# Chased scatters: GpSimd waits for a round's landing after it has issued the next round

## The chip, the cores and the metric

The kernel runs on one core of one Trainium2 chip. The metric is the device time of one execution in microseconds. Three runs of the kernel before took 3984.89 to 3989.91 us, with a median of 3987.77 us.

## The reference

The reference is a stack of four graph layers over 50000 nodes of 128 features, all with the same 25000 edges, which are sorted by their destination. Ahead of each layer the rows are normalised and cut at zero, and each layer's output is added to its input:

```python
h = relu(layernorm(x)); x = x + relational(h, 8 matrices, src, dst, edge_type)   # layer 0
h = relu(layernorm(x)); x = x + attention(h, q, k, v, src, dst)                  # layer 1
h = relu(layernorm(x)); x = x + two_sage_layers(h, src, dst)                     # layer 2
h = relu(layernorm(x)); x = x + gcn(h, src, dst)                                 # layer 3
```

Each of them has the same skeleton: gather the rows of the edges' sources, work on them, add up the messages that share a destination, and combine the sum of a node with a product of the node's own row. In layer 2 this happens twice (`mean @ W_neigh.T + x @ W_self.T + bias`, then a layernorm).

## The kernel before

The five passes are called phases: REL, ATT, SAGE0, SAGE1 and GCN. Each has an edge phase and after it a node phase.

In the edge phase, 196 tiles of 128 edges pass in 49 rounds of four tiles. GpSimd gathers the source rows with indirect DMAs (L732); the other engines normalise them and form running sums along the sorted edges, so that the last edge of a destination holds that destination's whole sum. In SAGE0, SAGE1 and GCN these sums stay in SBUF, in the tile `parked`. The list `last_i` holds for each edge either the row of its destination, when it is the last edge of it, or a row beyond the bound, which the DMA leaves out. So two rounds never write the same row.

In the node phase, 50000 rows pass in 98 groups of 512 nodes. SyncE issues the bulk transfers of a group from an order written out by hand: the load of the node's rows (`load_x`, L616), the load of the sums (`load_s`, L635), in SAGE1 a second load of rows (`load_x2`, L644), and the store of a finished group (`store`, L656). `run_steps` issues for each turn these stages with fixed lags: `load_x` of group g, `load_s` of group g-2 (SAGE1: g-3), `load_x2` of g-5, `store` of g-9 (SAGE1: 10, GCN: 7). The tile `ring` has 16 slots of a group each for all of them. ScalarE normalises a group (L1027) and takes the transposed rows (L1041); TensorE transposes (L1279), adds the bias (L1296), multiplies (L1303) and, where the sum is added on it, L1306; VectorE adds the sum, takes statistics and writes the row. All engines walk over the groups in a fixed order with fixed lags.

The scatter of `parked` into the DRAM table `sums` lies in the node phase of SAGE0, SAGE1 and GCN, and the node phase chases it. GpSimd has gathered the last round, waits until the rows were taken, and then runs over the 49 rounds with `scatter_parked` (wait for the round's tiles in `parked`, then four indirect DMAs, L764, each adding 16 to the semaphore `scattered[r % 2]`) and `round_landed` (wait for that semaphore at the value of round r, then add 1 to `rounds_landed`, L757). SyncE reads for each group from `due_i` how many rounds must have landed before the group's 512 sums are complete, and waits for `rounds_landed` ahead of the load (L634). As the edges are sorted, a round covers about two groups. GpSimd's next work is the first gather of the next phase, which waits for all stores of this one.

The edge phase of REL scatters too, in another way: `scatter` (L749) is a stage of the same loop as the gathers and has no wait for a landing.

Of the kernel before, what the change touches and what calls it, by code (L numbers as in the profile page):

```python
# [79 lines left out]
def run_steps(eng, stages, total, unroll, ahead=0, behind=0):  # L80

    deepest = max(lag for _, lag in stages)
    low = -(-(deepest + behind) // unroll) * unroll
    high = (total - 1 - ahead) // unroll * unroll

    def turn(it, i=None):
        for stage, lag in stages:
            if i is not None:  # L90
                stage(Step(i, unroll, it - lag))
            elif 0 <= it - lag < total:
                stage(Step(None, 1, it - lag))

    for it in range(low):
        turn(it)
    with eng.Fori(low // unroll, high // unroll) as i:
        for u in range(unroll):
            turn(u, i)
    for it in range(high, total + deepest):  # L100
        turn(it)


def gnn_stack_kernel(nc, x, src, dst, edge_type, w_rel, w_loop, b_loop, w_q, w_k, w_v,
# [26 lines left out]
    ROUNDS = TILES // TPR  # L131
# [29 lines left out]
    with ctx:  # L161
# [265 lines left out]
        def gate(eng):  # L427

            eng.sem_inc(s_gate, 1)

        def parity_first(phase, b):

            return phase * (ROUNDS // 2 + 1 - b)

        def seg_index(phase):
            return SEG_PHASES.index(phase)
# [7 lines left out]
        def normalised_before(phase):  # L444

            return [REL, SAGE0, GCN].index(phase) * ROUNDS
# [5 lines left out]
        def parked_before(phase):  # L452

            return CHASED.index(phase) * ROUNDS
# [221 lines left out]
        def _(pool):  # L676
# [33 lines left out]
            for phase in range(5):  # L710
# [7 lines left out]
                def gather(r, tiles=range(TPR)):  # L718
                    b = r.mod(GOT)
                    landed = gathered_c[b]  # L720
                    if tiles[0] == 0:

                        pool.wait_ge(gidx_ready.sem, gidx_ready.after(r, phase * ROUNDS))
                        if phase == ATT:
                            pool.wait_ge(a_h.sem, a_h.before(r, GOT))
                        elif phase == SAGE1:
                            pool.wait_ge(turned.sem, turned.before(r, GOT, seg_index(phase) * ROUNDS))
                        else:
                            pool.wait_ge(h_ready.sem, h_ready.before(r, GOT, normalised_before(phase)))
                        gate(pool)  # L730
                    for j in tiles:
                        pool.indirect_dma_start(  # L732
                            out=got[:, b, j, 0:width], out_offset=None, in_=table[:, :],
                            in_offset=bass.IndirectOffsetOnAxis(ap=gidx[:, b, j:j + 1], axis=0),
                            bounds_check=bound, oob_is_err=False).then_inc(landed.sem, 16)
# [18 lines left out]
                def round_landed(r):  # L754
                    b = r % 2
                    pool.wait_ge(scattered[b].sem, (parity_first(seg_index(phase), b) + r // 2 + 1) * 16 * TPR)
                    pool.sem_inc(rounds_landed.sem, 1)  # L757

                def scatter_parked(r):
                    pool.wait_ge(parked_ready.sem, parked_before(phase) + r + 1)  # L760
                    gate(pool)
                    for j in range(TPR):
                        t = r * TPR + j
                        pool.indirect_dma_start(  # L764
                            out=sums[:, :], out_offset=bass.IndirectOffsetOnAxis(ap=last_i[:, t:t + 1], axis=0),
                            in_=parked[:, t, :], in_offset=None,
                            bounds_check=bound, oob_is_err=False).then_inc(scattered[r % 2].sem, 16)

                def add_pair(r, q):
                    b = r.mod(DEEP)  # L770
                    if q == 0:
                        pool.wait_ge(sidx_ready.sem, sidx_ready.after(r, phase * ROUNDS))

                    pool.wait_ge(a_out.sem, a_out.after(r, 0, 2 * q + 2))
                    wait_landed(pool, a_acc, a_acc.after(r, 0, 32 * q))
                    gate(pool)
                    for j in (2 * q, 2 * q + 1):
                        pool.indirect_dma_start(  # L778
                            out=attsums[:, :], out_offset=bass.IndirectOffsetOnAxis(ap=sidx[:, b, j:j + 1], axis=0),
                            in_=att_out[:, b, j, :], in_offset=None, bounds_check=top, oob_is_err=True,  # L780
                            compute_op=ALU.add).then_inc(a_acc.sem, 16)

                if phase == ATT:

                    nc.gpsimd.memset(earlier[:, :, :], 1.0).then_inc(s_earlier, 1)
                    pool.wait_ge(s_earlier, 1)
                    nc.gpsimd.affine_select(out=earlier[:, :, :], in_=earlier[:, :, :], compare_op=ALU.is_gt, fill=0.0,
                                            base=0, pattern=[[P, 2], [-1, 2 * P]], channel_multiplier=1)\
                        .then_inc(s_earlier, 1)
                    run_steps(pool, [(lambda r: gather(r, range(0, 2)), 0), (lambda r: add_pair(r, 0), 4),  # L790
                                     (lambda r: gather(r, range(2, 4)), 0), (lambda r: add_pair(r, 1), 4)],
                              ROUNDS, GOT, behind=GOT)
                elif phase == REL:

                    run_steps(pool, [(gather, 0), (scatter, 5)], ROUNDS, GOT, behind=GOT)
                else:

                    run_steps(pool, [(gather, 0)], ROUNDS, GOT, behind=GOT)
                    if phase == SAGE1:
                        pool.wait_ge(turned.sem, turned.credit + (seg_index(phase) + 1) * ROUNDS)  # L800
                    else:
                        pool.wait_ge(h_ready.sem, h_ready.credit + normalised_before(phase) + ROUNDS)
                    gate(pool)
                    for r in range(ROUNDS):
                        scatter_parked(r)
                        round_landed(r)

                def fetch_dst(r):

# [1091 lines left out]
```

## Time and profile before

| | |
|---|---|
| median of three runs | 3987.77 us |
| the profiled execution, and its span | 3989.55 us, 3987.8 us |
| TensorE busy | 2607.0 us (65%) |
| VectorE busy | 2485.5 us (62%) |
| GpSimd busy | 2469.2 us (62%) |
| ScalarE busy | 1729.7 us (43%) |
| DMA | 638.48 MB, 160 GB/s over the span |
| edge phase, node phase of SAGE0 | about 1900 to 2132 us, 2132 to 2548 us |
| of SAGE1 | about 2548 to 2815 us, 2815 to 3300 us |
| of GCN | about 3580 us begins the last node phase, which ends the kernel |

The times in a row are microseconds from the start of the span unless it says ns. A row of the chain of waits says by which operation, engine and line the way to the end of the span is filled; a row of a group says how often an instruction ran, its mean, and what ended the idle time before it; a row of the timeline begins with the start and the length, and has in brackets at its end how long the engine was idle before it and what ended that. SPq is SyncE's sequencer, which issues DMAs; DMA share is the mean busy share of the 16 DMA engines; PEclk is the granted share of TensorE's full clock.

### The profile page before, as it was taken

The numbers are of one execution on the slowest core, as the hardware profiler recorded it, in microseconds if no ns is written. First come the engines' busy times: TensorE is split into PE (matmuls) and PEld (weight loads), VectorE is DVE, ScalarE is ACT, GpSimd is POOL, SyncE is SP. The second block draws the span as 40 slices with busy tenths as digits, with TensorE's granted clock in tenths as the row PEclk, the third lists the DMA queues.
The fourth block names the chain that finished last, engine by engine and source line by source line (L and its number), as shares of the span: only waits on it lengthen the run. The fifth ranks groups of instructions, "written<-read, shape, count | busy, mean of one in ns | idle before, by whom it ended". The sixth has DMA issues, their size and how long they took to land.

```text
span 3987.8 us, 66355 instructions
## 1 busy us (share of the span) xinstructions
PE 2607.0 (65%) x14044; PEld 2073.0 (52%) x14044; DVE 2485.5 (62%) x10828; ACT 1729.7 (43%) x4561; POOL 2469.2 (62%) x2378
## 2 busy tenths in 40 slices
PE   6888878884656665000998777566776774666666
PEld 3444447664555554000886555455665663556666
DVE  6777768884545454687666655444556565556666
ACT  2333337774444443011445555311344444555555
POOL 5777736667888887445776555577534445764443
PEclk9999989997777777555666776555778875559988
DMA  7355548883333333897224766422577773226766
GB/s 276 109 199 213 193 135 255 265 268 80 42 41 41 41 41 34 263 311 244 52 52 133 222 221 219 153 52 52 187 228 238 227 245 89 52 56 215 227 215 214
DMA packets 328229, 638.48 MB, mean 160 GB/s; under 512 B 61072, under 2 KB 89776, under 8 KB 321992
## 3 DMA queue, kind: packets, MB, share of 16 engines
q1 hardware_dynamic: 233406, 501.99, 38.4%
q0 software_dynamic: 90944, 133.85, 15.3%
q10 hardware_dynamic: 3786, 1.65, 0.2%
q8 instruction: 27, 0.44, 0.0%
q14 instruction: 66, 0.54, 0.0%
HBM read 371.35 MB, written 277.50 MB: 163 GB/s over the span
## 4 chain that ended last, share of the span: by engine, by line
DMA 18%; POOL 18%; issue 15%; DVE 5%; ACT 1%; PE 1%; POOLq 0%; DVEq 0%; SPq 0%; ACTq 0%
DMA sums<-parked,last_i 14%; POOL sums L764 11%; POOL got L732 7%; DMA got<-rowsg,gidx 2%; DVE out_stats L1691 2%; DMA got<-rows,gidx 1%; PE bank L1163 1%; DVE out_mv L1698 1%; ACT out_sd L1066 1%; DVE n_t L1791 1%; ACT e_h L901 1%; DVE e_stats L1473 0%; DVE den L1783 0%; DMA rows<-ring 0%; DMA ring<-sums 0%
## 5 line engine op out<-in xcount | busy, mean ns | idle before, releaser
L764 POOL DMA_INDIRECT sums<-parked,last_i x588 | 601.2, 1023 | 679.7 <-DMA sums<-parked,last_i 512.8
L732 POOL DMA_INDIRECT got<-rows,gidx x588 | 602.1, 1024 | 214.0 <-issue 169.3
L1027 ACT ACTIVATE n_h<-ring 128x128 f32<-128x128 f32 x1176 | 483.3, 482 | 219.0 <-DVE ring L1747 137.8
L1306 PE MATMUL bank<-ring,ident 128*128 128x128 f32 x2352 | 513.7, 305 | 0.0
L1303 PE MATMUL bank<-w_t,n_ht 128*128 128x128 f32 x1568 | 363.6, 359 | 134.5 <-DMA ring<-sums 134.2
L1279 PE MATMUL bank<-ident,n_h 128*128 128x128 f32 x1176 | 226.0, 324 | 309.2 <-ACT n_h L1027 289.3
L1173 PE MATMUL bank<-parked 128*128 128x512 f32 x784 | 375.6, 623 | 75.5 <-DVE parked L1565 72.5
L1306 PEld LDWEIGHTS bank<-ring,ident 128*128 128x128 f32 x2352 | 415.5, 221 | 0.0
L1163 PE MATMUL bank<-ident,e_h 128*128 128x128 f32 x588 | 138.5, 380 | 395.6 <-ACT e_h L901 394.0
L1303 PEld LDWEIGHTS bank<-w_t,n_ht 128*128 128x128 f32 x1568 | 293.0, 255 | 199.6 <-DMA ring<-sums 163.1
L778 POOL DMA_INDIRECT attsums<-ring,sidx x196 | 312.7, 1596 | 79.8 <-issue 64.7
L1279 PEld LDWEIGHTS bank<-ident,n_h 128*128 128x128 f32 x1176 | 151.8, 162 | 356.9 <-ACT n_h L1027 337.9
L1457 DVE COPY gidx<-src_i 128x4 int32 (+1 forms) x225 | 42.0, 187 | 457.0 <-DMA got<-rows,gidx 212.8
L1163 PEld LDWEIGHTS bank<-ident,e_h 128*128 128x128 f32 x588 | 94.6, 191 | 443.0 <-ACT e_h L901 365.2
L901 ACT ACTIVATE e_h<-got 128x128 f32<-128x128 f32 x588 | 242.1, 483 | 157.8 <-DMA got<-rows,gidx 94.3
L820 POOL DMA_INDIRECT got<-rows,didx x196 | 196.5, 1003 | 150.3 <-SPq L663 85.2
L1173 PEld LDWEIGHTS bank<-parked 128*128 128x128 f32 x784 | 147.0, 197 | 239.8 <-issue 161.9
L1041 ACT ACTIVATE n_ht<-bank 128x512 f32<-128x512 f32 x294 | 175.5, 597 | 208.1 <-PE bank L1279 206.6
L1691 DVE BATCH_NORM_STATS2 in_stats<-ring 128x6 f32<-128x128 f32 x784 | 167.8, 277 | 140.2 <-DMA ring<-rows 130.9
L1243 PE MATMUL bank<-ident,e_h 128*128 128x128 f32 x392 | 83.1, 350 | 254.3 <-ACT e_h L967 254.3
L749 POOL DMA_INDIRECT sums<-psum_out,sidx x196 | 193.1, 985 | 87.2 <-issue 58.3
L732 POOL DMA_INDIRECT got<-in_x_dram,gidx x196 | 200.1, 1021 | 73.2 <-issue 55.1
(190 smaller groups left out, 6660.2 us busy)
## 6 DMA issues: line engine op xcount, KB each, us to landing
ring<-sums SPq DMA_DIRECT2D x392, 264.0 KB, 3.1
ring<-rows SPq DMA_DIRECT2D x392, 264.0 KB, 3.9
rows<-ring SPq DMA_DIRECT2D x294, 264.0 KB, 3.5
ring<-attsums SPq DMA_DIRECT2D x98, 264.0 KB, 4.5
rowsg<-ring SPq DMA_DIRECT2D x98, 264.0 KB, 3.1
ring<-rowsg SPq DMA_DIRECT2D x98, 264.0 KB, 4.6
sums<-parked SPq DMA_DIRECT2D x16, 1584.0 KB
attsums<-parked SPq DMA_DIRECT2D x16, 1584.0 KB
```

The costliest lines, as they stand in the source:

```text
L732: pool.indirect_dma_start(out=got[:, b, j, 0:width], out_offset=None, in_=table[:, :], in_offset=bass.IndirectOffsetOnAxis(ap=gidx[:, b, j ...
L764: pool.indirect_dma_start(out=sums[:, :], out_offset=bass.IndirectOffsetOnAxis(ap=last_i[:, t:t + 1], axis=0), in_=parked[:, t, :], in_off ...
L778: pool.indirect_dma_start(out=attsums[:, :], out_offset=bass.IndirectOffsetOnAxis(ap=sidx[:, b, j:j + 1], axis=0), in_=att_out[:, b, j, :] ...
L820: pool.indirect_dma_start(out=got[:, b, j, :], out_offset=None, in_=rows1[:, :], in_offset=bass.IndirectOffsetOnAxis(ap=didx[:, b, j:j + 1 ...
L901: last = nc.scalar.activation(e_h[:, b, j, :], got[:, c, j, 0:D], ACT.Relu, bias=got[:, c, j, COL_C:COL_C + 1], scale=got[:, c, j, COL_A:C ...
L1027: last = nc.scalar.activation(n_h[:, b, k, :], x_data(phase, g)[:, k, :], ACT.Relu, bias=x_col(phase, g, k, COL_C), scale=x_col(phase, g, ...
L1163: last = nc.tensor.transpose(bank[0][:, j * P:(j + 1) * P], rows, ident[:, :])
L1173: last = nc.tensor.matmul(bank[1][:, :], lhsT=w_rel_sb[:, rel, :], rhs=e_htm[:, b, rel, :], start=(rel == 0), stop=(rel == NREL - 1))
L1279: last = nc.tensor.transpose(bank[b][:, k * P:(k + 1) * P], rows, ident[:, :])
L1303: last = nc.tensor.matmul(o, lhsT=n_ht[:, b, k * P:(k + 1) * P], rhs=node_w[phase], start=(bias is None), stop=(not summed and k == K - 1))
L1306: last = nc.tensor.matmul(o, lhsT=ident[:, :], rhs=s_rows(phase, g)[:, k, 0:D], start=False, stop=(bias is None or k == K - 1))
L1691: last = nc.vector.bn_stats(self.stats_[:, g.mod(2), k, :], self.source(g, k))
```

## The change

The loop of the chased scatters issues round 0 ahead of the loop, and inside the loop waits for round r-1 when round r has been issued. The wait for the last round follows the loop. `scatter_parked` and `round_landed` are as before, and so is everything else.

```diff
                     gate(pool)
-                    for r in range(ROUNDS):
+                    scatter_parked(0)
+                    for r in range(1, ROUNDS):
                         scatter_parked(r)
-                        round_landed(r)
+                        round_landed(r - 1)
+                    round_landed(ROUNDS - 1)
```

Two rounds that follow each other use different semaphores, `scattered[0]` and `scattered[1]`, so the wait for round r-1 does not count what round r has landed.

## Rows read from the trace of the kernel before

**Rows 1.** The chain that ended last, by line, page part 4: share of the span.
```profile
DMA sums<-parked,last_i 14%; POOL sums L764 11%; POOL got L732 7%; DMA got<-rowsg,gidx 2%; DVE out_stats L1691 2%; DMA got<-rows,gidx 1%; PE bank L1163 1%; DVE out_mv L1698 1%; ACT out_sd L1066 1%; DVE n_t L1791 1%; ACT e_h L901 1%; DVE e_stats L1473 0%; DVE den L1783 0%; DMA rows<-ring 0%; DMA ring<-sums 0%
```

**Rows 2.** SyncE's waits, SAGE0 node phase: waiter, releaser, total us, times, longest.
```profile
SPq L635 <- POOLq L757: 139.5, 48, 4.9
```

**Rows 3.** Timeline of SyncE: load after the first signal of SAGE0, after the last.
```profile
2141.45 0.33 SPq L635 DMA_DIRECT2D ring<-sums  x1
...
2532.33 0.33 SPq L635 DMA_DIRECT2D ring<-sums  x1
```

**Rows 4.** The scatters by node phase, SAGE0, SAGE1, GCN: busy, mean ns, idle before.
```profile
L764 POOL DMA_INDIRECT sums<-parked,last_i x196 | 204.0, 1041 | 194.4 <-DMA sums<-parked,last_i 142.3 <-issue 52.1
...
L764 POOL DMA_INDIRECT sums<-parked,last_i x196 | 207.1, 1057 | 272.2 <-DMA sums<-parked,last_i 215.8 <-issue 52.8 <-DVE parked L1552 3.6
...
L764 POOL DMA_INDIRECT sums<-parked,last_i x196 | 190.2, 970 | 213.2 <-DMA sums<-parked,last_i 154.7 <-issue 51.3 <-ACT parked L939 7.2
```

**Rows 5.** Timeline of GpSimd, start of SAGE0: first, fourth and fifth scatter.
```profile
2135.23 1.01 POOL L764 DMA_INDIRECT sums<-parked,last_i  x1 [4.34 <-issue]
...
2139.12 0.97 POOL L764 DMA_INDIRECT sums<-parked,last_i  x1 [0.31 <-issue]
2142.29 0.97 POOL L764 DMA_INDIRECT sums<-parked,last_i  x1 [2.19 <-DMA sums<-parked,last_i]
```

**Rows 6.** Windows: length, busy PE, PEld, DVE, ACT, POOL (counts), PEclk, DMA share, GB/s.
```profile
600.00:850.00 250.00, 213.53 (x1483) 173.15 (x1483) 221.07 (x1478) 184.21 (x493) 167.02 (x210) 0.97 0.86 264
1720.00:1780.00 60.00, 0.00 (x0) 0.00 (x0) 52.73 (x303) 7.05 (x24) 28.90 (x23) 0.50 0.95 313
2141.45:2532.33 390.88, 277.90 (x1256) 204.48 (x1257) 230.94 (x1035) 229.24 (x577) 200.05 (x192) 0.71 0.69 220
2814.79:3288.38 473.59, 340.64 (x1991) 291.80 (x1992) 282.55 (x1208) 203.05 (x650) 203.14 (x192) 0.81 0.73 235
3579.91:3973.30 393.39, 264.76 (x1886) 247.22 (x1887) 248.93 (x1420) 228.15 (x574) 186.22 (x192) 0.90 0.69 218
```

**Rows 7.** Timeline of GpSimd: a round's first gather in SAGE1's edge phase.
```profile
2575.22 1.00 POOL L732 DMA_INDIRECT got<-rowsg,gidx  x1 [0.30 <-issue]
```

**Rows 8.** Timeline of ScalarE and TensorE: SAGE0 at either clock, GCN at the lower.
```profile
2313.10 1.65 ACT L1027 ACTIVATE n_h<-ring 128x128 f32<-128x128 f32 x4 [0.75 <-DMA ring<-rows]
...
2316.16 1.65 ACT L1027 ACTIVATE n_h<-ring 128x128 f32<-128x128 f32 x4
...
2307.21 1.12 PE L1279 MATMUL bank<-ident,n_h 128*128 128x128 f32 x4 [1.96 <-ACT n_h L1027]
2308.26 0.60 PE L1296 MATMUL bank<-bias_bf,ones_bf 3*128 3x512 bf16 x1
...
2310.66 1.06 PE L1279 MATMUL bank<-ident,n_h 128*128 128x128 f32 x4
...
3704.25 0.63 PE L1303 MATMUL bank<-w_gcn_sb,n_ht 128*128 128x128 f32 x2
...
3705.11 0.64 PE L1303 MATMUL bank<-w_gcn_sb,n_ht 128*128 128x128 f32 x2
...
3705.96 0.97 PE L1279 MATMUL bank<-ident,n_h 128*128 128x128 f32 x4
3706.77 0.39 PE L1303 MATMUL bank<-w_gcn_sb,n_ht 128*128 128x128 f32 x2
```

**Rows 9.** Two lines' instructions: shortest/median/longest ns, first and last start.
```profile
L764 POOL DMA_INDIRECT sums<-parked,last_i x588: 966/970/1517, 2135.2 to 3968.9; - x196
...
L1816 DVE TENSOR_TENSOR ring<-n_t,mid_a x98: 672/674/714, 2159.6 to 2545.3; 128x512 f32<-128x512 f32 x98
```

**Rows 10.** DMA queues, 2150 to 2530 us: packets, MB, share of 16 engines.
```profile
q1 hardware_dynamic: 39398, 73.98, 62.3%
q0 software_dynamic: 5966, 9.97, 7.1%
```

**Rows 11.** The scatters of REL's edge phase, page part 5; columns as rows 4.
```profile
L749 POOL DMA_INDIRECT sums<-psum_out,sidx x196 | 193.1, 985 | 87.2 <-issue 58.3
```

## The prediction

> **What bounds the kernel now.** I read the page's chain of waits first. The two largest named entries are the landing of `sums<-parked,last_i` (14% of the span) and the issue of the same DMAs on GpSimd, L764 (11%) [rows 1]. Both lie in three stretches, the node phases SAGE0, SAGE1 and GCN, where GpSimd scatters 49 rounds of four DMAs. A node phase cannot be read from totals of the whole span, so the rest goes stage by stage.
>
> Next come SyncE's own waits inside these phases. In SAGE0 it waits 139.5 us at L635, the load of `sums`, for GpSimd's signal L757, in 48 rounds 2.9 us each [rows 2]; SAGE1 and GCN look the same. So the node work is late because the signal of a round is late.
>
> The signals come at a fixed pace. From the load of `sums` that the first signal of SAGE0 releases to that which the last one releases there are 2532.33 - 2141.45 = 390.9 us [rows 3]. I cut the stretches of SAGE1 and GCN in the same way (the four loads that bound them look the same) and got 473.6 and 393.4 us [rows 6]. Each holds 48 rounds: 8.14, 9.87 and 8.20 us a round. A round covers two groups of 512 nodes (98 groups, 49 rounds), so the group's period is 4.07, 4.93 and 4.10 us.
>
> A round divides as follows. In SAGE0 a scatter is 1.041 us of GpSimd and 0.305 us lie between two of a round [rows 4, 5], so four of them take 4 x 1.041 + 3 x 0.305 = 5.08 us. Then GpSimd idles 142.3 / 48 = 2.96 us for the landing; in SAGE1 215.8 / 47 = 4.59, in GCN 154.7 / 47 = 3.29 [rows 4]. Part of this idle time is not the landing: at the start of SAGE0 the last scatter ends at 2140.09, SyncE is released at 2141.45 at the latest, and the next scatter starts at 2142.29 [rows 3, 5]. So the landing took about 1.3 us of the 2.2 us of idle time and some 0.88 us went into getting going again. Landings behind the last issue are then about 2.1, 3.7 and 2.4 us.
>
> The other engines have room in these phases: with 0.71 to 0.90 of the clock granted, TensorE is busy 72% at most, VectorE 63%, and the DMA engines work 0.69, 0.73 and 0.69 of the time [rows 6].
>
> **The change, part by part.** Nothing is added to the work: the same 588 scatters, 147 waits and 147 signals. Two things move.
>
> *The landing leaves the round.* GpSimd now waits for round r-1 after it has issued round r. The landing (2.1 to 3.7 us) lies beside an issue of 5.1 us, so the wait is met when it is reached, and 0.3 us between rounds takes the place of idle 2.96 to 4.59. Gathers show the row of DMAs with nothing waited for: 1.00 us each and 0.30 between, also across the border of rounds [rows 7]. The round becomes 5.08 + 0.31 = 5.39 us in SAGE0, about the same in SAGE1 (1.057 us a scatter) and 5.1 in GCN: 2.55 to 2.75 us a group. Behind the waiting instruction stand only GpSimd's own next scatters and its signals, and SyncE alone waits for those. The order on SyncE's queue is untouched.
>
> *The first signal comes later.* Before, it came 6.2 us after the first scatter (2135.23 to 2141.45) [rows 3, 5]. Now it comes after eight issues, 2 x 4.86 + 0.30 = 10.1 us. This costs 3.9 us in each phase, 11.7 in all. The last signal has no such price, since GpSimd will be ahead by then.
>
> *What is late next.* At 2.6 us a group the scatters no longer set the pace; the node work does. Its period has these bounds.
>
> SAGE0: ScalarE normalises (1.65 us), TensorE transposes that (0.66), ScalarE takes the result (0.60) before it may normalise the next group. The rows give 2313.10 to 2316.16 = 3.06 us for one turn at full clock. At the lower clock TensorE's own turn, from transpose to transpose, is 2307.21 to 2310.66 = 3.45 [rows 8]. The DMA work of a group is 0.69 x 4.07 = 2.81 us; a stretch of the ATT node phase holds 0.95 [rows 6], which would make 2.96. SyncE, without its waits, used 8.14 - 2.9 = 5.2 us for two groups, 2.6 each, and is no bound. So SAGE0 lies between 3.06 and 3.45; I take 3.2, nearer the full clock because TensorE pauses less than now. Saved: 390.9 - 96 x 3.2 = 83.7.
>
> SAGE1: four DMAs a group make 0.73 x 4.93 = 3.60 us of DMA work; at 0.95 that is 3.79, at the 0.86 that the REL node phase holds 4.19 [rows 6]. I take 4.0, a share of 0.90. Saved: 473.6 - 384 = 89.6.
>
> GCN: the same loop of ScalarE and TensorE as SAGE0, 3.06, below; above it the REL node phase, with three transfers a group too and one more set of statistics: 1483 matmuls, 21 a group, make 70.6 groups in 250 us, 3.54 each [rows 6]. I take 3.25. Saved: 393.4 - 312 = 81.4.
>
> Sum: 83.7 + 89.6 + 81.4 - 11.7 = 243. The profiled execution took 3989.55 us (span 3987.8 and some 1.8 around it), 1.8 more than the median of the runs, 3987.77. So 3989.55 - 243 = 3746.5, and less 1.8 for the median: 3745. With all lower ends 97.1 + 109.8 + 99.6 - 11.7 = 294.8 is saved, which gives 3693; with all upper ends 59.7 + 71.4 + 53.6 - 11.7 = 173.0, which gives 3815.
>
> *A rule against it.* A scatter takes 966 ns at least and 1517 at most [rows 9]; the mean is 1041 and 1057 in SAGE0 and SAGE1, 970 in GCN [rows 4]. In the first two VectorE runs operations of two SBUF inputs (L1816, 674 ns) [rows 9]. The Trainium skill, "SBUF — State Buffer", section "Who interferes with whom", says that a VectorE instruction with two SBUF inputs and a GpSimd instruction that reads SBUF shut each other out for a whole instruction. The rows agree with it in kind. What it would make of the time stands as rival 1.
>
> **The rivals.**
>
> 1. *GpSimd's issue becomes the bound in SAGE0.* VectorE will be denser, and if every scatter met the longest case, a round would be 4 x 1.517 + 4 x 0.305 = 7.29 us, 3.64 a group. That saves 390.9 - 349.6 = 41 in SAGE0 where I have 84; SAGE1 (4.0) and GCN (no such mean) stay. Time 3787. For it: the means above. Against: L1816 fills only 0.67 of some 3.2 us, so most scatters should miss it.
>
> 2. *The landing still gates.* With two rounds under way the round lasts (landing + 0.88 + 5.08) / 2, which passes 6.4 us from a landing of 6.8 on. Landings do grow with traffic: 2.1 us in SAGE0, 3.7 in SAGE1. Take 9.5 us, two and a half times the mean of SAGE1 [rows 4]: that makes 7.7 us a round in SAGE0 (saves 20) and 7.6 in GCN (saves 30), and leaves SAGE1 at 4.0 a group. Time 3860. Against it: the scatters' queue carries 7.1% of the DMA engines' time, bulk loads 62.3% [rows 10], so there is hardly a queue of their own. The Trainium skill, "DMA: Bandwidth & Descriptors", section "Queues, rings and completion order", says that a DMA engine takes turns between its rows packet by packet; by that, 5966 packets in 46.7 rounds on 16 engines, 8 a round, would each wait for one bulk packet of about 0.1 us (62.3% of 380 us on 16 engines over 39398 packets), an estimate of 0.8 us on a landing, and this rival would not come about.
>
> 3. *TensorE stays at the lower level* (0.5) through all three phases. GCN's turn is then four times 0.86 (3704.25 to 3705.11) plus 0.81 for the transposes (3705.96 to 3706.77) = 4.25 [rows 8]; SAGE1 with its bias (0.60) 4.85; SAGE0 3.45. Saved 59.7 + 8.0 - 14.6 - 11.7 = 41; time 3946. Against: the REL node phase, TensorE busy 85%, had 0.97 granted; GCN has 0.90 now with longer pauses than it will have [rows 6].
>
> 4. *Slower: depth is punished.* If a second round under way stretches each landing fivefold (two rounds' small writes and the bulk loads in each other's way at the DMA engines), SAGE0's round is (10.4 + 5.96) / 2 = 8.2 us, SAGE1's (18.6 + 6.03) / 2 = 12.3, GCN's (12.0 + 5.67) / 2 = 8.8: +2, +117 and +31, and the 11.7 of the first signals. Time 4150. It decides from a landing of 10.3 us in SAGE0, 13.7 in SAGE1 and 10.7 in GCN. For it: landing rises faster than the DMA share from SAGE0 to SAGE1. Against: in the REL edge phase GpSimd issues the same scatters with no wait for a landing, 196 of them at 985 ns [rows 11], and gathers with several rounds under way hold 5.2 us a round [rows 7].
>
> 5. *The change doesn't do what it says*: the queue lets no second round begin. The pace stays, the first signals come later: at most +11.7, 3999. The issue of REL's scatters speaks against it [rows 11].
>
> **How the numbers follow.** Forecast 0.80, rival 1 0.06, rival 2 0.05, rival 3 0.04, rival 4 0.03, rival 5 0.02. The range is 3685 to 3840: the lower ends (3693) rounded outward; above, the upper ends with rival 1 in SAGE0 (3834), likewise. Left out are rivals 2 to 5, 0.14, and little of the forecast. A difference of 0.2% (8 us) is about what a measurement tells from none. Faster: 0.80 + 0.06 + 0.05 + 0.04 = 0.95. Rival 4 is slower, rival 5 lies at the border and is divided: slower 0.04, same 0.01.
>
> **What the profile would show.** Right: the idle time of L764 on its landing falls from 512.8 us to under 50 and the scatters of a phase end about 260 us after its first, 120 or more before the phase; SyncE's waits at L635 on L757 nearly vanish after the first and are put down to slots instead; DMA share near 0.88 in SAGE0 and GCN and 0.90 in SAGE1; periods of 3.2, 4.0 and 3.25; TensorE's clock in SAGE0 above 0.71. Wrong in the pace: L635 still waiting for L757 (rivals 1 and 2; the mean of L764 tells which), or a granted clock near 0.5 (rival 3). Wrong in sign: landings of 10 us and more.

## The result: 3615 us, and the profile after

The changed kernel takes 3615.1 us (median of 8 runs, 3612.39 to 3621.77) beside 3986.3 for the kernel before in the same session: ratio 0.9074, 95% interval 0.9062 to 0.9085. The forecast was 3745 with a range of 3685 to 3840. The direction was right; the gain is half as large again as forecast, and the time lies 70 us below the range.

The page after, the parts that answer to [rows 1, 4]. First the chain of waits by line, then the scatters' group of the whole span (count, busy us, mean ns, idle time before with what ended it).

```profile
POOL got L732 8%; POOL sums L764 8%; ACT n_h L1029 4%; DMA got<-rowsg,gidx 3%; DMA sums<-parked,last_i 2%; DVE out_stats L1693 2%; PE bank L1281 2%; DMA got<-rows,gidx 1%; PE bank L1165 1%; DVE out_mv L1700 1%; ACT out_sd L1068 1%; SPq L633 1%; DVE n_t L1793 1%; DMA ring<-rows 1%; ACT e_h L903 1%
...
L764 POOL DMA_INDIRECT sums<-parked,last_i x588 | 622.5, 1059 | 204.8 <-issue 180.3
```

The landing has left the chain (14% to 2%). ScalarE's normalising (L1029, which was L1027; all lines behind the change moved by two) and TensorE's transposes (L1281) have come in. Here are the three node phases, each cut from its first load of `sums` to its last; the columns are those of [rows 6].

```profile
2133.83:2413.09 279.26, 203.70 (x1235) 146.51 (x1235) 234.34 (x1020) 219.93 (x568) 210.46 (x191) 0.96 0.95 307
2696.67:3028.95 332.28, 270.35 (x1998) 226.17 (x1999) 282.85 (x1214) 203.78 (x651) 211.88 (x191) 0.98 0.99 336
3319.28:3598.01 278.73, 234.67 (x1886) 214.34 (x1887) 248.96 (x1419) 222.28 (x574) 185.38 (x191) 0.99 0.95 309
```

Divided by the 97 steps between 98 loads, a group's period is 2.88 us in SAGE0, 3.43 in SAGE1 and 2.87 in GCN. The same cut of the kernel before, which ends with the last load (one load later than [rows 6]), gives 392.35, 475.55 and 394.85 us, or 4.04, 4.90 and 4.07 a group.

So the phases gave 113.1, 143.3 and 116.1 us, 372.5 together. The two spans differ by 376.1. Another 7.6 us lie ahead of SAGE0's first load, 6.5 of them in REL's node phase, which the change does not touch, and 4.0 were lost in what lies between the cuts. TensorE's granted clock rose from 0.71, 0.81 and 0.90 [rows 6] to 0.96 and more, and its busy time in SAGE0 fell from 278 to 204 us for almost the same matmuls (1256 and 1235 in the two stretches).

GpSimd at the start of SAGE0 (answers to [rows 5]), rounds 0 and 1, and SyncE's first load (answers to [rows 3]):

```profile
2127.62 1.01 POOL L764 DMA_INDIRECT sums<-parked,last_i  x1 [4.40 <-issue]
...
2131.51 0.97 POOL L764 DMA_INDIRECT sums<-parked,last_i  x1 [0.30 <-issue]
2132.78 0.97 POOL L764 DMA_INDIRECT sums<-parked,last_i  x1 [0.30 <-issue]
2134.06 0.97 POOL L764 DMA_INDIRECT sums<-parked,last_i  x1 [0.30 <-DMA sums<-parked,last_i]
```
```profile
2133.83 0.33 SPq L635 DMA_DIRECT2D ring<-sums  x1
```

The border of the round (2131.51 to 2132.78) is as short as any other step. And the first load starts at 2133.83, 6.21 us after the first scatter, as before (6.22), although three scatters of round 1 had not begun by then. SyncE waits for signals hardly at all now. Behind the first load of SAGE0 there are 16.0 us in 13 waits, where there were 139.5 in 48 (answers to [rows 2]).

```profile
SPq L635 <- POOLq L757: 16.0, 13, 3.5
```

### The profile page after: what moved, and what is told of

It reads as the page before. It is cut to its first block, busy times and chain, and to the rows that moved or that the text cites. A ratio compares the mean times of both kernels' runs of the same rounds, so it can differ in the third digit from the quotient of the medians.

```text
span 3611.7 us, 66355 instructions
## 1 busy us (share of the span) xinstructions
PE 2418.1 (67%) x14044; PEld 1902.7 (53%) x14044; DVE 2491.6 (69%) x10828; ACT 1718.1 (48%) x4561; POOL 2491.6 (69%) x2378
## 4 chain that ended last, share of the span: by engine, by line
POOL 16%; issue 15%; DMA 7%; DVE 6%; ACT 6%; PE 3%; SPq 2%; ACTq 0%; POOLq 0%; DVEq 0%
POOL got L732 8%; POOL sums L764 8%; ACT n_h L1029 4%; DMA got<-rowsg,gidx 3%; DMA sums<-parked,last_i 2%; DVE out_stats L1693 2%; PE bank L1281 2%; DMA got<-rows,gidx 1%; PE bank L1165 1%; DVE out_mv L1700 1%; ACT out_sd L1068 1%; SPq L633 1%; DVE n_t L1793 1%; DMA ring<-rows 1%; ACT e_h L903 1%
## 5 line engine op out<-in xcount | busy, mean ns | idle before, releaser
L764 POOL DMA_INDIRECT sums<-parked,last_i x588 | 622.5, 1059 | 204.8 <-issue 180.3
L1029 ACT ACTIVATE n_h<-ring 128x128 f32<-128x128 f32 x1176 | 482.3, 482 | 48.8 <-DVE ring L1749 42.8
L1308 PE MATMUL bank<-ring,ident 128*128 128x128 f32 x2352 | 458.5, 277 | 0.0
L1308 PEld LDWEIGHTS bank<-ring,ident 128*128 128x128 f32 x2352 | 360.9, 194 | 0.0
L1281 PE MATMUL bank<-ident,n_h 128*128 128x128 f32 x1176 | 197.0, 291 | 191.3 <-ACT n_h L1029 171.1
L1305 PE MATMUL bank<-w_t,n_ht 128*128 128x128 f32 x1568 | 281.8, 293 | 64.0 <-DMA ring<-sums 63.8
L1305 PEld LDWEIGHTS bank<-w_t,n_ht 128*128 128x128 f32 x1568 | 219.1, 196 | 116.2 <-DMA ring<-sums 90.5
L1281 PEld LDWEIGHTS bank<-ident,n_h 128*128 128x128 f32 x1176 | 126.8, 143 | 245.9 <-ACT n_h L1029 227.1
L732 POOL DMA_INDIRECT got<-rowsg,gidx x196 | 195.3, 996 | 86.4 <-issue 50.9
L1043 ACT ACTIVATE n_ht<-bank 128x512 f32<-128x512 f32 x294 | 175.5, 597 | 158.2 <-PE bank L1281 154.7
```

Source lines behind the costliest of these rows:

```text
L732: pool.indirect_dma_start(out=got[:, b, j, 0:width], out_offset=None, in_=table[:, :], in_offset=bass.IndirectOffsetOnAxis(ap=gidx[:, b, j ...
L764: pool.indirect_dma_start(out=sums[:, :], out_offset=bass.IndirectOffsetOnAxis(ap=last_i[:, t:t + 1], axis=0), in_=parked[:, t, :], in_off ...
L1029: last = nc.scalar.activation(n_h[:, b, k, :], x_data(phase, g)[:, k, :], ACT.Relu, bias=x_col(phase, g, k, COL_C), scale=x_col(phase, g, ...
L1281: last = nc.tensor.transpose(bank[b][:, k * P:(k + 1) * P], rows, ident[:, :])
L1305: last = nc.tensor.matmul(o, lhsT=n_ht[:, b, k * P:(k + 1) * P], rhs=node_w[phase], start=(bias is None), stop=(not summed and k == K - 1))
L1308: last = nc.tensor.matmul(o, lhsT=ident[:, :], rhs=s_rows(phase, g)[:, k, 0:D], start=False, stop=(bias is None or k == K - 1))
```

## The experiments

All of them start from the changed kernel. Periods are taken as above, from the first load of `sums` to the last, over 97. Where it says "from the 11th to the 91st load", the start and the end of a phase do not count.

**Half of the change.** The landing is waited for after every second round.

```diff
-                    scatter_parked(0)
-                    for r in range(1, ROUNDS):
-                        scatter_parked(r)
-                        round_landed(r - 1)
-                    round_landed(ROUNDS - 1)
+                    for r in range(0, ROUNDS, 2):
+                        pair = range(r, min(r + 2, ROUNDS))
+                        for q in pair:
+                            scatter_parked(q)
+                        for q in pair:
+                            round_landed(q)
```

> Part of the change: GpSimd issues two rounds of scatters and then waits for the landing of both, so two rounds are under way but every second landing stays on its path. Theory A (the change gained by taking each landing out of GpSimd's serial loop): two rounds cost 8 issues (10.2 to 10.9 us), one landing of 2.1 to 3.7 us and 0.6 us of getting going again, so a group's period is about 3.35 us in SAGE0, 3.8 in SAGE1, 3.3 in GCN; time about 3730 us, ratio to the kernel before 0.935. Theory B (what counts is that two rounds' writes are under way together at the DMA engines): nearly the whole gain of the change, periods 2.9, 3.45, 2.9, time within 1% of 3615 us.

Measured: 3782.3 us, ratio 0.9506 (0.9490 to 0.9522). The phases, and the scatters of SAGE0:

```profile
2134.39:2480.66 346.27, 248.81 (x1264) 182.31 (x1264) 231.38 (x1035) 228.43 (x579) 196.25 (x191) 0.81 0.79 249
2759.74:3137.19 377.45, 291.48 (x2008) 246.46 (x2009) 284.92 (x1221) 205.70 (x657) 210.09 (x191) 0.92 0.90 295
3426.05:3762.81 336.76, 249.04 (x1891) 230.34 (x1892) 249.94 (x1425) 226.54 (x575) 185.32 (x191) 0.94 0.81 255
```
```profile
L764 POOL DMA_INDIRECT sums<-parked,last_i x195 | 200.1, 1026 | 146.6 <-DMA sums<-parked,last_i 95.5 <-issue 51.1
```

Periods of 3.57, 3.89 and 3.47: between the old and the new ones, as theory A has it, and far from theory B's full gain. They are 2 to 7% above A's numbers, and the time is 52 us above its 3730. The reason stands in the second row: GpSimd idled 95.5 us over 24 pairs, 4.0 us each, where I had counted 2.1 for the landing and 0.9 for getting going. A pair in SAGE0 is 8 x 1.026 + 7 x 0.305 + 4.0 = 14.3 us, 3.59 a group, close to the measured 3.57. So it is the wait in GpSimd's loop that held the phases back, not a lack of writes under way.

**The turn of ScalarE and TensorE.** Only the order of ScalarE's stages in SAGE0 and GCN is changed.

```diff
-                    SAGE0: [(mid_root, 5), (take_turned, 1), (normalise, 0)],
+                    SAGE0: [(mid_root, 5), (normalise, 0), (take_turned, 1)],
...
-                    GCN: [(in_root, 1), (take_turned, 2), (normalise, 1)],
+                    GCN: [(in_root, 1), (normalise, 1), (take_turned, 2)],
```

> The change, and in SAGE0 and GCN ScalarE normalises the next group before it takes the transposed rows of the last one, so that it does not wait for TensorE in between. Theory A (with the scatters out of the way SAGE0 and GCN run at the turn of ScalarE and TensorE, 2.88 us a group, 0.56 us of it ScalarE's wait for the transposes): both periods fall, to the next bound, 2.65 to 2.8 us; 10 to 40 us less than 3615. Theory B (GpSimd's issue sets SAGE0's pace, 2.83 us a group): SAGE0 stays at 2.85 or more, only GCN falls. Theory C (the DMA engines, at a share of 0.97, set the pace of both): neither falls by more than 2%, time 3605 to 3615.

Measured: 3649.8 us, ratio 0.9171 (0.9156 to 0.9187): 1% slower than the change. SAGE0's 273.97 us make 2.82 a group, but GCN went from 2.87 to 315.93 / 97 = 3.26, which no theory had. ScalarE's turn in GCN, first of the change, then of this kernel:

```profile
3460.23 1.64 ACT L1029 ACTIVATE n_h<-ring 128x128 f32<-128x128 f32 x4
3461.76 0.29 ACT L1017 ACTIVATE in_sd<-in_mv,eps_col 128x4 f32<-128x4 f32 x1
3462.61 0.60 ACT L1043 ACTIVATE n_ht<-bank 128x512 f32<-128x512 f32 x1 [0.56 <-PE bank L1281]
3463.10 1.64 ACT L1029 ACTIVATE n_h<-ring 128x128 f32<-128x128 f32 x4
```
```profile
3452.21 1.65 ACT L1029 ACTIVATE n_h<-ring 128x128 f32<-128x128 f32 x4 [1.01 <-issue]
3453.76 0.57 ACT L1043 ACTIVATE n_ht<-bank 128x512 f32<-128x512 f32 x1
3454.24 0.28 ACT L1017 ACTIVATE in_sd<-in_mv,eps_col 128x4 f32<-128x4 f32 x1
3455.50 1.65 ACT L1029 ACTIVATE n_h<-ring 128x128 f32<-128x128 f32 x4 [0.97 <-issue]
```

In the change a turn is 3463.10 - 3460.23 = 2.87 us, the whole period of the phase, with 0.56 of waiting for the transposes in it. In the new order that wait is gone, but ScalarE takes the transposed rows (L1043) ahead of the root (L1017); VectorE needs the root for the scales without which ScalarE can't normalise, and ScalarE idles 0.97 us there. VectorE's row for the last of these scales ends 0.09 us before ScalarE goes on at 3455.50:

```profile
3455.28 0.13 DVE L1749 SCALAR_TENSOR_TENSOR ring<-in_mv,ring 128x4 f32<-128x4 f32 x1
```

The turn is 3.29, longer by 0.42, and the period grew by 0.39 with it. This shows that ScalarE's turn sets GCN's pace in the new order. That the turn of the two engines set it in the change already, and SAGE0's too, is read from what ScalarE waits for: in 240 us of SAGE0 (2160 to 2400) and 230 us of GCN (3345 to 3575), almost nothing but the transposes (us in total, times, longest).

```profile
ACT n_ht L1043 <- PE bank L1281: 47.8, 81, 1.1
ACT n_h L1029 <- DMA ring<-rows: 2.6, 3, 1.0
...
ACT n_ht L1043 <- PE bank L1281: 42.5, 76, 0.6
```

TensorE waits there for ScalarE's normalised rows and nothing else that the view lists, 65.4 us in 78 waits of SAGE0. In the new order the period of SAGE0, whose rows bring the scales with them, fell by 2%. The same order in SAGE0 alone:

> The change, and in SAGE0 alone ScalarE normalises the next group before it takes the transposed rows. Theory A (in SAGE0 the turn of ScalarE and TensorE binds at 2.88 us, and the DMA engines or GpSimd stand right behind it): SAGE0's period is 2.82 as in the run that changed GCN too; 5 us less than 3615, ratio to the change 0.9985. Theory B (the 2% in SAGE0 was by chance): no difference.

Measured: 3603.6 us, ratio 0.9079 (0.9067 to 0.9092) to the kernel before, measured at 3970.7 in that session. Against the change's 0.9074 that is no difference. SAGE0 took 276.77 us, 2.85 a group, where the change had 2.88: too little to be seen in the total. ScalarE's waits for the transposes are gone, but others have taken their place. These are ScalarE's longest and all of SyncE's from 2160 to 2400:

```profile
ACT n_h L1029 <- DMA ring<-rows: 39.7, 49, 2.8
...
SPq L635 <- POOLq L757: 1.8, 3, 0.9
SPq L656 <- DVE ring L1818: 1.8, 5, 0.5
```

ScalarE waits for loaded rows. SyncE, which issues the loads, waits 3.6 us of these 240, so its queue is full: from the 11th to the 91st load its own instructions take 2.84 us of the 2.89 of a group. What stands right behind the turn is SyncE's queue, which neither theory named.

**SAGE1 with less to load.** The second load of rows brings 16 numbers of one row in four.

```diff
-                    sp.dma_start(out_rows(phase, g), rows2[span(g), :].rearrange("(p k) c -> p k c", k=K))\
+                    sp.dma_start(out_rows(phase, g)[:, 0:1, 0:16],
+                                 rows2[span(g), :].rearrange("(p k) c -> p k c", k=K)[:, 0:1, 0:16])\
```

> The change, and SAGE1's second load of rows brings 16 numbers of one row in four instead of four whole rows, so the output lacks them; every wait stays. Theory A (SAGE1 is bound by the DMA engines, at a share of 1.0, after the change): its four transfers become three and its period falls from 3.43 to 2.9 to 3.1 us, where VectorE or GpSimd takes over; 30 to 50 us less than 3615. Theory B (SAGE1 is bound by its engines or by SyncE's issue): its period stays within 3% of 3.43, while the DMA share falls to 0.77. SAGE0 and GCN stay at 2.88 under both.

Measured once: 3588.9 us. SAGE0 (280.03 us) and GCN (278.45) stay; SAGE1:

```profile
2696.24:3004.77 308.53, 268.47 (x2004) 225.77 (x2005) 281.06 (x1214) 206.15 (x654) 221.68 (x191) 0.99 0.92 282
```

The period falls from 3.43 to 3.18, in theory A's direction but short of its 2.9 to 3.1, and the time is 26 us below 3615 where A had 30 to 50. It does not show that the DMA engines set the pace, for their share is now 0.92 and the phase still follows SyncE's queue. In the change SyncE waits 3.7 us from 2720 to 3000 in all:

```profile
SPq L635 <- POOLq L757: 1.4, 5, 0.5
SPq L656 <- DVE ring L1846: 1.2, 4, 0.5
SPq L616 <- PE bank L1281: 1.1, 1, 1.1
```

With less to load it waits 3.7 us from 2720 to 2980. What became shorter on the queue is one instruction, SyncE's read of the due number of rounds from `due_i` (L633). Here it is from 2720 to 2980 (shortest/median/longest ns), first in the change, then in this kernel:

```profile
L633 SPq TENSOR_LOAD <-due_i x73: 349/837/1133, 2723.5 to 2977.1; - x73
...
L633 SPq TENSOR_LOAD <-due_i x80: 270/503/1037, 2723.2 to 2978.8; - x80
```

From the 11th to the 91st load the mean of this read fell from 0.78 to 0.51 us and the period from 3.51 to 3.24. The two runs with half of the scatters and with none (below) have 0.73 and 0.62, with periods of 3.44 and 3.33. The period less the read, which leaves the DMA issues and the small instructions of SyncE, is 2.73, 2.73, 2.71 and 2.71 us in these four. So SAGE1 goes at the pace of SyncE's queue, as theory B allowed, though the queue got shorter when there was less to move, which B had not foreseen. That the DMA traffic acts on the pace through the length of this read is argued from the four means. A run without the read was not made, and whether the DMA engines, at 0.99 in the change, would have held the phase at nearly the same pace is open.

**Half of the scatters.** The loop of a round runs over two tiles instead of four (and the wait counts two).

```diff
...
-                    for j in range(TPR):
+                    for j in range(2):
                         t = r * TPR + j
```

> The change, with only two of a round's four scatters issued in the three node phases, so half of the sums do not reach the table; waits and signals stay. GpSimd's round is half as long. Theory A (SAGE0 and GCN at the turn of ScalarE and TensorE): both stay at 2.85 to 2.88 us a group; SAGE1, bound by the DMA engines of which scatters take 9%, falls by 3 to 5%, to 3.3; time about 3600. Theory B (GpSimd's issue bounds SAGE0): SAGE0 falls to 2.75 or less, GCN stays. Theory C (DMA engines bound all three): all three fall by 4 to 5%, time about 3570.

Measured once: 3600.4 us. SAGE0 took 279.46 us (2.88 a group), SAGE1 325.98 (3.36), GCN 279.82 (2.88).

```profile
2129.67:2409.13 279.46, 202.04 (x1250) 145.67 (x1249) 236.32 (x1019) 219.69 (x568) 96.60 (x95) 0.98 0.92 292
```

GpSimd's scatters in SAGE0 fell from 210 us to 97 and the DMA share from 0.95 to 0.92, and from the first load to the last the phase took what it took with all of them. Its first load waits for fewer scatters, though, so this stretch holds more of the phase's start. From the 11th to the 91st load SAGE0 has 2.88 us a group, where the change has 2.93; GCN has 2.883 and 2.885. So neither GpSimd's issue nor the scatters' traffic costs GCN anything after the change, and they cost SAGE0 2% at most (one execution of each). SAGE1 gains 2%, where I had expected 3 to 5.

**Nothing to chase.** No scatters at all; the signals come at once.

```diff
-                    pool.wait_ge(scattered[b].sem, (parity_first(seg_index(phase), b) + r // 2 + 1) * 16 * TPR)
                     pool.sem_inc(rounds_landed.sem, 1)
...
-                    for j in range(TPR):
+                    for j in range(0):
```

> The change, with none of the three node phases' scatters issued, so the sums of SAGE0, SAGE1 and GCN stay those of REL; the signals come at once. This is the node work's own pace with nothing to chase. Theory A (after the change SAGE0 and GCN run at the turn of ScalarE and TensorE, and SAGE1 at the DMA engines): SAGE0 and GCN stay at 2.85 to 2.88 us a group; SAGE1 falls a little further below the 3.36 of the run with half of the scatters, to 3.25 to 3.32. Theory B (the scatters' traffic or GpSimd sets a pace after the change): SAGE0 and GCN fall below 2.8. In both, the first load comes some 6 us earlier in each phase; time 3570 to 3590 under A, under 3560 under B.

Measured once: 3589.2 us.

```profile
2129.19:2412.84 283.65, 206.91 (x1270) 149.91 (x1268) 239.65 (x1027) 221.80 (x573) 0.00 (x0) 0.97 0.86 269
2690.43:3007.68 317.25, 272.96 (x2026) 229.49 (x2026) 283.98 (x1218) 207.57 (x655) 0.00 (x0) 0.99 0.96 319
3290.96:3573.79 282.83, 238.52 (x1910) 217.87 (x1909) 253.20 (x1442) 224.92 (x581) 0.00 (x0) 0.99 0.86 269
```

SAGE0 and GCN need 2.92 us a group from first to last load, no less than with the scatters (their first loads come earlier, so the stretch holds the filling of the pipeline too), with the DMA engines at 0.86. From the 11th to the 91st load both need 2.88, as with half of the scatters. SAGE1 needs 3.27. This is all that hiding the chase could bring: the change left 4 to 5% of SAGE1, 2% of SAGE0 and nothing of GCN.

**SAGE0 undone.** The old loop for SAGE0, the new one for SAGE1 and GCN (`if phase == SAGE0:` ahead of the two loops).

> The change in SAGE1 and GCN alone; SAGE0 waits for each round's landing as before. Theory A (each node phase gains for itself): SAGE0 has its old period of 4.04 us, SAGE1 and GCN keep 3.43 and 2.87; time 3615 plus some 113 = 3728 us, ratio to the kernel before 0.936. Rival (the phases gain from each other, by TensorE's clock or by what one leaves to the next): SAGE1 or GCN differ by more than 2% from the change, and the time from 3728 by more than 10.

Measured: 3722.5 us, ratio 0.9379 (0.9364 to 0.9393), as theory A has it.

```profile
2130.40:2520.32 389.92, 281.48 (x1261) 207.45 (x1262) 229.59 (x1035) 229.84 (x579) 199.36 (x192) 0.71 0.69 221
2800.79:3132.05 331.26, 270.43 (x2001) 226.50 (x2002) 282.84 (x1214) 204.44 (x653) 211.37 (x191) 0.98 0.99 337
```

SAGE0 is back at 4.02 us with its clock of 0.71, in the same execution in which SAGE1 has 3.42 with 0.98; GCN took 278.56 us. The phases gain each for itself, and the granted clock of SAGE0 went back with SAGE0's loop alone.

**Three rounds under way.** Three semaphores, and the wait for round r-2.

```diff
-                    scatter_parked(0)
-                    for r in range(1, ROUNDS):
+                    scatter_parked(0)
+                    scatter_parked(1)
+                    for r in range(2, ROUNDS):
                         scatter_parked(r)
-                        round_landed(r - 1)
+                        round_landed(r - 2)
+                    round_landed(ROUNDS - 2)
                     round_landed(ROUNDS - 1)
...
```

> The change with one more round under way: GpSimd waits for round r-2 when it has issued round r, on three semaphores of its own. Theory A (with two rounds under way the landing is off GpSimd's path: 13 us of idle time are left on it, and the node work sets the pace): time within 0.3% of 3615 us, periods the same. Rival (landings still hold something back, by late signals): 10 us or more gained, first of all in SAGE1, whose landings are the longest.

Measured: 3612.3 us, ratio 0.9096 (0.9082 to 0.9110): no better than the change (0.9062 to 0.9085). SAGE1 took 332.40 us (with two rounds 332.28). Two rounds are enough here: with them GpSimd's longest gap that a landing ended was 0.3 us, the ordinary step between two scatters.

## Why the prediction was wrong, point by point

**What bounds the kernel: right.** The wait for each landing was on the path of all three phases; with every second wait gone the periods went 41% (SAGE0), 69% (SAGE1) and 50% (GCN) of their way, and with SAGE0's waits back, SAGE0 alone went back.

**The landing leaves the round: right.** GpSimd's idle time for landings fell from 512.8 us to 13.4, which is 44 gaps of 0.30 us, the ordinary step; so nothing was waited for. The mean of a scatter rose from 1.041 and 1.057 to 1.099 and 1.106 us in SAGE0 and SAGE1 and stayed at 0.97 in GCN, so a round came to about 5.7 us in SAGE0, where 5.4 was forecast, still below the 5.76 us that two groups of node work take.

**The first signal comes later, 11.7 us: wrong.** It came at the same distance, 6.20 to 6.21 us in all three phases. The issue of a scatter takes GpSimd's time, but its sequencer had passed the four of round 1 and stood at the wait for round 0 while three of them had not begun; the signal left when round 0 had landed.

**What is late next: the step that failed.** The three periods were taken as 3.2, 4.0 and 3.25 us, between lower ends of 3.06, 3.79 and 3.06 that were no lower bounds. Measured: 2.88, 3.43 and 2.87. In SAGE0 and GCN the term of the turn was mis-sized. In SAGE1 DMA work was taken as what sets the pace, and SyncE's queue, which is full after the change, had no term.

- *SAGE0 and GCN.* The mechanism was right: the turn of ScalarE and TensorE at full clock. The size was off. I read 3.06 us from a single turn, 2313.10 to 2316.16 [rows 8], in a kernel where the phase was waiting for late loads. Undisturbed the turn is 2.87, as the rows of GCN above show; there the next normalising starts 0.49 us after ScalarE begins to take the transposed rows, in the row I used 0.66 us after. On top of it I put 0.14 and 0.19 us for the lower clock, which was not there: 0.96 and 0.99 were granted. SyncE's queue, set aside at 2.6 us a group as no bound, took 2.83 in SAGE0 and 2.82 in GCN from the 11th to the 91st load and stands right behind the turn. Cost: 29 us in SAGE0 (113.1 saved for 83.7), 35 in GCN (116.1 for 81.4).
- *SAGE1.* The term was DMA work at a share of 0.90, with 0.95 as the ceiling, and the ceiling was not one. A share of 0.95 came from the ATT node phase [rows 6], where VectorE, busy 0.88, may as well have set the pace; SAGE1 reached 0.99. The DMA work of a group is no constant either: 0.73 x 4.90 = 3.58 us before, 0.99 x 3.43 = 3.40 after, for the same bytes. Cost: 54 us (143.3 for 89.6).

SyncE's queue was weighed for SAGE0 only. The trace before had its size for SAGE1 too (from 2814.8 to 3290.4):

```profile
SPq L635 <- POOLq L757: 426.0, 48, 262.7
```

The longest of these 48 waits lies ahead of the first load. The other 47 make 163.3 us, so SyncE itself used (475.55 - 163.3) / 97 = 3.2 us a group, four DMAs and the read of `due_i` among them. The measured 3.43 lies between that and the 3.79 of the prediction's lower end. As the DMA work fills 3.40 of the 3.43 us too, the runs do not say how much faster SAGE1 would have gone with a shorter queue.

With the signals these are 29.4 + 34.7 + 53.7 + 11.7 = 129.5 of the 130 us between 3745 and 3615.1. The 3.6 us by which the two spans differ outside the three cuts are within what executions of one kernel differ by.

**The rivals.** Rival 1, GpSimd's issue as SAGE0's bound: the scatters did get longer, and 81 of SAGE0's 196 began inside an L1818 (L1816 before), where the prediction had most of them miss it. But a round came to 5.7 us and not to 7.29, and halving the scatters took 2% off SAGE0 at most. Rivals 2, 4 and 5 fell with the idle time of 13.4 us. Rival 3 fell with the granted clock.

**The tests of the profile.** Idle time on the landing and the clock came out as said. SyncE's waits for signals nearly vanished, but none to speak of were put down to slots in their place (2.1 us in SAGE0): SyncE's queue is nearly full without them. The scatters of SAGE0 end 277 us after the first instead of 260, and 8 us ahead of the last load instead of 120; the 120 follows from my own periods for SAGE1 only; at 3.2 us a group SAGE0 would have had some 50. The DMA shares were 0.95, 0.99 and 0.95 where 0.88 and 0.90 were forecast, which goes with the shorter periods.

**The range.** It reached from the lower ends of all three terms upward. As these were single readings from phases that something else held back, a floor below them belonged in the range: the sums of busy time (ScalarE's 2.39 us a group in SAGE0, 229.24 / 96) were in the table of windows, and SyncE's time without its waits in the trace.

## What to carry to other kernels

Where a loop that issues, waits for the landing and then signals sets the pace, as here, one more round under way takes the landing out of it if the issue of a round takes longer than its landing; a third round brought nothing here. When a wait that holds back a whole phase goes, the next bound is not to be read from durations inside that phase: a turn of two engines there contains waits for late loads, TensorE stands at a lower clock, and a DMA share of 0.95 seen elsewhere is a ceiling only if nothing else set the pace there. Count every queue that issues, less its waits, as a bound in every stage; here SyncE's was nearly full in all three. Take the shortest undisturbed turn or the busy sums as the lower end, and look for the run that leaves out what is chased: it gives the new floor directly.

## What the runs showed of the hardware

GpSimd's sequencer runs ahead of its scatters by several instructions, waits and signals included: the signal of round 0 left before the second scatter of round 1 began (2133.83 and 2134.06 above). In SAGE1 and GCN the first loads start at 2696.67 and 3319.28, the second scatters of round 1 at 2696.91 and 3319.52.

A scatter is held up by one kind of VectorE instruction. Of SAGE0's 196 scatters in the kernel after, the 81 that begin inside an L1818 take 0.31 us longer in the mean, the 75 that begin inside an L1804 no longer than the rest. VectorE's two large operations of SAGE0, and GpSimd beside them, in the kernel after (L1818 reads SBUF twice, L1804 PSUM and SBUF):

```profile
2334.71 0.67 DVE L1818 TENSOR_TENSOR ring<-n_t,mid_a 128x512 f32<-128x512 f32 x1
2335.84 0.69 DVE L1804 TENSOR_TENSOR n_t<-bank,ring 128x512 f32<-128x512 f32 x1 [0.17 <-PE bank L1305]
2337.58 0.67 DVE L1818 TENSOR_TENSOR ring<-n_t,mid_a 128x512 f32<-128x512 f32 x1
```
```profile
2333.92 0.97 POOL L764 DMA_INDIRECT sums<-parked,last_i  x1 [0.31 <-issue]
2335.20 1.02 POOL L764 DMA_INDIRECT sums<-parked,last_i  x1 [0.30 <-issue]
2336.53 0.97 POOL L764 DMA_INDIRECT sums<-parked,last_i  x1 [0.30 <-issue]
2337.81 1.29 POOL L764 DMA_INDIRECT sums<-parked,last_i  x1 [0.30 <-issue]
```

The scatter at 2335.20 begins 0.18 us before L1818 ends and is 0.05 longer than 0.97; that at 2337.81 begins 0.44 before the end of the next one and is 0.32 longer. VectorE is not held up in return: the L1818 at 2334.71 begins while the scatter of 2333.92 runs, and keeps its 0.67. In GCN, whose large operations read PSUM, the mean stays at 0.971. The Trainium skill, "SBUF — State Buffer", section "Who interferes with whom", has the rule that was weighed in the prediction, a lock for whole instructions. These rows agree with it where the scatter starts second, and not where VectorE does.

The DMA engines held a share of 0.99 and 336 GB/s over the 332 us of SAGE1, 338 GB/s from 2700 to 2800, and used 5% less of their time for a group's bytes than before the change.

SyncE's read of one number from `due_i` took 0.27 to 1.13 us in the two rows of SAGE1 above. Its mean from the 11th to the 91st load was 0.33 us in GCN of the run with the new order in both phases, where SyncE waits 0.84 us a group, and 0.675 in GCN of the change, where it waits 0.07.
